# Warm-up, mask and GpSimd's order of splits in the head of an attention layer in three-product fp32r

### Which function is being tuned?

```python
output = einsum('bni,io->bno', x, weight)
q = einsum('bni,io->bno', x, wq)
k = einsum('bni,io->bno', x, wk)
alpha = einsum('bno,bmo->bnm', q, k)
alpha = maximum(alpha, 0.0) * (adj != 0)
alpha = softmax(alpha, axis=1)
y = layernorm(x + einsum('bnm,bmo->bno', alpha, output))   # over the features, eps 1e-5
```

### What was edited?

Eight warm-up matmuls instead of six. In unit 0, VectorE makes the mask of group 0 after all four low parts of q. ScalarE makes both parts of x_hi of group 2 after the high parts of S, and both of T's high parts of group 2 after element 1. GpSimd goes from s, s, s, s, x, x, t, (inverse deviation), t, (inverse deviation) to x, t, s, t, (inverse deviation), s, s, (inverse deviation), s, x, with the low parts of S in the order in which the products use them (products 6, 7, 5, 3). TensorE waits for each of them at its own product.

```diff
--- before.py
+++ after.py
@@ -14,7 +14,7 @@
 PACK = 4
 HALF = P // 2
 EPS = 1e-5
-WARM_UP = 6
+WARM_UP = 8
 RING = 7
 COLS = 8
 SCRATCH = 1024
@@ -394,15 +394,21 @@
                         pe.wait_ge(u2_done, nth(u, 0))
                 if k == 6:
                     if j == 0:
-                        pe.wait_ge(s_lo_done, 4)
+                        if u == 1:
+                            pe.wait_ge(s_lo_done, 1)
                         for g in UNITS[u]:
                             wait_t_lo(pe, g, 0)
                     else:
                         pe.wait_ge(u3_done, nth(u, 0))
-                if k == 7 and j == 1:
-                    pe.wait_ge(c22_done, nth(u, 0))
+                if k == 7:
+                    if j == 1:
+                        pe.wait_ge(c22_done, nth(u, 0))
+                    elif u == 1:
+                        pe.wait_ge(s_lo_done, 2)
                 if k == 5:
                     if j == 0:
+                        if u == 1:
+                            pe.wait_ge(s_lo_done, 3)
                         for g in UNITS[u]:
                             wait_t_lo(pe, g, 1)
                     else:
@@ -414,6 +420,8 @@
                         pe.wait_ge(c12_done, nth(u, 0))
                 if k == 3:
                     if j == 0:
+                        if u == 1:
+                            pe.wait_ge(s_lo_done, 4)
                         for g in UNITS[u]:
                             wait_x_lo(pe, g, 1)
                     else:
@@ -588,6 +596,8 @@
                     split_q0(3)
                     split_s(2)
                     split_s(3)
+                    split_x(2, 0)
+                    split_x(2, 1)
                 else:
                     before = elements(u - 1)
                     more = u < LAST
@@ -623,10 +633,8 @@
                     split_probs(E)
                     split_v(E)
                     if u == 0 and e == 1:
-                        split_x(2, 0)
-                        split_x(2, 1)
-                    if u == 0 and e > 1:
-                        split_t(2, e - 2)
+                        split_t(2, 0)
+                        split_t(2, 1)
                     if 0 < u < LAST - 1 and 4 <= e < 6:
                         split_x(2 * u + 2, e - 4)
                     if 0 < u < LAST - 1 and e >= 6:
@@ -677,7 +685,7 @@
                                         ALU.subtract).then_inc(c_lo_done, 1)
 
             def split_s(n):
-                pool.wait_ge(s_hi_done, n + 1)
+                pool.wait_ge(s_hi_done, 4)
                 nc.gpsimd.tensor_tensor(s_lo[:, n, :, :], s_sum[:, n, :, :], f32(s_hi[:, n, :, :]),
                                         ALU.subtract).then_inc(s_lo_done, 1)
 
@@ -700,14 +708,16 @@
                     split_t(1, 1)
                     for n in range(4):
                         sum_t(2, n)
-                    for n in range(4):
-                        split_s(n)
                     split_x(2, 0)
+                    split_t(2, 0)
+                    split_s(S_AT[6])
+                    split_t(2, 1)
+                    inverse_deviation(here[0])
+                    split_s(S_AT[7])
+                    split_s(S_AT[5])
+                    inverse_deviation(here[1])
+                    split_s(S_AT[3])
                     split_x(2, 1)
-                    split_t(2, 0)
-                    inverse_deviation(here[0])
-                    split_t(2, 1)
-                    inverse_deviation(here[1])
                     continue
                 before = elements(u - 1)
                 more = u < LAST
@@ -894,9 +904,9 @@
                     sum_s(2, 0, 2, a11, a21, ALU.subtract)
                     sum_s(3, 2, 3, a12, s_sum[:, 1, :, :], ALU.subtract)
                     split_q0(1)
-                    make_mask(0)
                     split_q0(2)
                     split_q0(3)
+                    make_mask(0)
                 else:
                     before = elements(u - 1)
                     residual(before[-2])
```

### What did one profiled run look like?

One profiled execution on the slowest core, in us unless ns is written; L12 is line 12 of the kernel. 1 busy time (PEld: TensorE's weight loads), 2 busy tenths in 40 slices (PEclk: granted clock), 3 DMA queues, 4 the chain that ended last, 5 costly groups with the idle time before them and its releaser, 6 DMA issues.

```text
span 886.8 us, 13884 instructions
## 1 busy us (share of the span) xinstructions
PE 871.1 (98%) x4898; PEld 784.9 (89%) x4898; DVE 720.0 (81%) x1590; ACT 495.3 (56%) x948; POOL 655.9 (74%) x481
## 2 busy tenths in 40 slices
PE   9999999999999999999999999999999999999996
PEld 5879989898898989989898898989989898898996
DVE  3887878889787888878878787887878878788775
ACT  5554655646565564654646556464664646556454
POOL 3998696877868778697877868778687786968530
PEclk9999999999999999999999999999999999999999
DMA  8151533525243351533616334252533616334141
GB/s 307 36 190 49 181 98 107 186 65 196 97 133 129 105 193 60 167 98 105 201 51 204 103 114 149 95 189 73 166 96 107 202 49 191 119 101 162 40 140 48
DMA packets 46869, 113.10 MB, mean 128 GB/s; under 512 B 5200, under 2 KB 5200, under 8 KB 42576
## 3 DMA queue, kind: packets, MB, share of 16 engines
q1 hardware_dynamic: 46800, 112.22, 38.7%
HBM read 78.64 MB, written 33.55 MB: 127 GB/s over the span
## 4 chain that ended last, share of the span: by engine, by line
PE 89%; DVE 5%; POOL 3%; ACT 1%; issue 1%; DMA 0%; ACTq 0%; DVEq 0%; POOLq 0%
PE vs_psum L439 26%; PE vs_psum L430 19%; PE vs_psum L455 18%; PE q_psum L430 14%; PE out_psum L465 10%; DVE probs_lo L828 2%; POOL t_sum L665 1%; DVE v_lo L833 1%; ACT v_hi L529 1%; POOL t_lo L670 1%; DVE alpha L810 1%; POOL s_lo L681 1%; POOL x_lo L641 1%; DVE neg_max L817 0%; PE out_psum L352 0%
## 5 line engine op out<-in xcount | busy, mean ns | idle before, releaser
L641 POOL TENSOR_TENSOR x_lo<-xT_raw,x_hi 128x1024 fp32r<-128x1024 f32 x62 | 149.4, 2421 | 83.8 <-ACT x_hi L502 65.1
L546 ACT ACTIVATE x_rows<-x_rows,shift,rstd 128x512 f32<-128x512 f32 x128 | 102.7, 815 | 167.6 <-DVE shift L858 163.4
L670 POOL TENSOR_TENSOR t_lo<-t_sum,t_hi 128x1024 fp32r<-128x1024 f32 x62 | 150.2, 2433 | 47.7 <-ACT t_hi L510 47.7
L439 PE MATMUL vs_psum<-moving_hi,x_hi 128*128 128x384 f32 x512 | 171.9, 336 | 0.0
L439 PE MATMUL vs_psum<-moving_hi,x_lo 128*128 128x384 f32 x512 | 171.6, 335 | 0.0
L439 PE MATMUL vs_psum<-moving_lo,x_hi 128*128 128x384 f32 x512 | 171.6, 335 | 0.0
L455 PE MATMUL vs_psum<-moving_hi,x_hi 128*128 128x256 f32 x512 | 143.9, 281 | 1.5 <-DVE moving_lo L876 1.5
L455 PE MATMUL vs_psum<-moving_hi,x_lo 128*128 128x256 f32 x512 | 144.5, 282 | 0.0
L455 PE MATMUL vs_psum<-moving_lo,x_hi 128*128 128x256 f32 x512 | 144.3, 282 | 0.0
L687 POOL TENSOR_TENSOR rstd<-var_eps,minus_half 128x1 f32<-128x1 f32 x128 | 73.7, 576 | 79.2 <-DVE var_eps L853 79.2
L676 POOL TENSOR_TENSOR moving_lo<-tmp,moving_hi 128x512 fp32r<-128x512 f32 (+1 forms) x96 | 119.4, 1267 | 11.4 <-ACT moving_hi L523 11.4
(11 more groups left out here) (117 smaller groups left out, 2057.6 us busy)
## 6 DMA issues: line engine op xcount, KB each, us to landing
xT_raw<-xT SPq DMA_DIRECT2D x32, 1024.0 KB, 5.7
x_rows<-rows SPq DMA_DIRECT2D x128, 256.0 KB, 3.9
y_rows<-x_rows SPq DMA_DIRECT2D x128, 256.0 KB, 2.9
adj<-adjT SPq DMA_DIRECT2D x32, 256.0 KB, 4.4
wqk_raw<-wqkT SPq DMA_DIRECT2D x4, 512.0 KB, 5.2
w_raw<-w SPq DMA_DIRECT2D x1, 1024.0 KB, 10.2
```

The source lines that it names most:

```text
L439: mm = nc.tensor.matmul(vs_psum[:, E % 2, V0:V0 + LEFT], data[:, slot, i, E % PACK, :], mov[:, i, 0:3, :], start=(n == 0), stop=(n == 3 * ...
L546: nc.scalar.activation(x_rows[:, E % RING, :], x_rows[:, E % RING, :], ACT.Identity, bias=shift[:, c:c + 1], scale=rstd[:, c:c + 1]).then_ ...
L641: nc.gpsimd.tensor_tensor(x_lo[:, g % 3, 2 * part:2 * part + 2, :, :], xT_raw[:, 2 * part:2 * part + 2, :, :], f32(x_hi[:, g % 3, 2 * part ...
L670: nc.gpsimd.tensor_tensor(t_part(t_lo, u, g, 2 * part), t_sum[:, 2 * part:2 * part + 2, :, :], f32(t_part(t_hi, u, g, 2 * part)), ALU.subt ...
```

### How long did it take before?

| | |
|---|---|
| Time, median of 3 runs | 888.25 us (886.18 to 888.44) |
| Profiled execution: its time, its span | 888.66 us, 886.8 us |
| TensorE, matmuls | 871.1 us busy, 98% |
| VectorE | 720.0 us, 81% |
| GpSimd | 655.9 us, 74% |
| ScalarE | 495.3 us, 56% |
| Load of one group into `xT_raw` (1 MB), issue to landing | 5.7 us, median of 32 |
| Granted TensorE clock, 0 to 800 us | 1.00 |

### What was expected?

After the head TensorE was taken to bound the kernel, busy 98% of the span. The terms -3.2 + 4.2 - 1.0 summed to 0, and some tenths less; forecast 887.5 us, range 884.8 to 890.0 us.

### Faster or slower?

New time over old: 1.0028, so close to no change.

The changed kernel took 890.13 us (median of 9 runs, 889.49 to 891.04), the kernel before 887.99 us (9 runs, 886.18 to 888.70). The ratio is 1.0028, with a 95% interval of 1.0018 to 1.0038: slower by 2.1 us or, by the ratio, 2.5 us. It is clear of noise, a little less than 0.3%, and 0.13 us above the range that was forecast.

The account below looks back on a forecast made before the run.

Parts of the forecast that it names:

- The waits that go: TensorE's waits in the first 52 us for the low part of q (1.5 us) and T's low part of group 2 (1.7 us) vanish.
- The late load: Group 3's x, fetched after GpSimd's x_lo of group 2 at 54.84 us, lands at 60.5 us; later waits cost 4.2 us.
- the term of -1.0 us for the clock: In the head, two extra warm-up matmuls fill a 0.87 us gap; TensorE's clock may rise earlier, saving 1 us on average.
- the sum of zero: Whole kernel: -3.2 us of waits, +4.2 us from the late load, -1.0 us of clock, together 0.
- the gains: Waits of 3.2 us gone and 1.0 us of clock; the kernel takes 884 us if the load is early enough.
- some tenths less of time: On top of the sum: some tenths of a us saved where GpSimd meets less of VectorE.
- The rival for a slower kernel: GpSimd's delay of 3.8 us is passed on to unit 2 in full, giving 892 us; slower had chance 0.07.

### Why was the prediction wrong?

**The main cause.** The changed kernel took 890.13 us instead of 887.99 us because the load of group 3's x was issued 5.4 us later: at 54.49 us instead of 49.13 us. The transfer waits until both halves of x_lo of group 2 are made, and the change put the second half last in GpSimd's queue. With that one call moved back up and all else as changed, the kernel took 886.03 us instead of 890.13 us (3.8 us less by the ratios to the kernel before); with that one call moved back in the kernel before, it took 890.37 us against 887.38 us beside it. In GpSimd's old order (the four low parts of S first), all else as changed, the same call was worth 1.3 us (889.38 against 888.04 us). That was forecast, but its net size was not: the prediction had it cancelled.

**The waits that go.** The prediction said that 1.5 us of waiting for the low part of q and 1.7 us for T's low part would go. They went: the changed kernel's list of TensorE's waits has neither. But waits of 0.8 and 2.5 us at attend (the product of probabilities and v) in unit 0, which the prediction didn't have, stood there instead.

**The late load.** It said that x_lo of group 2, made last, would end at 54.84 us, the data be there at 60.5 us, and the last split of c end near 74.0 us. Measured were 54.42, 60.04 and 73.75 us. It said, too, that the 3.2 us come back as later waits and about 1.0 us more. At the end of the scores of element 4 the kernel was 1.27 us behind the one before. This step held within about half a microsecond at each point. In its 3.2 us it held less: only 1.3 us of waiting stood in front of the late data (0.64 and 0.66 us), as the waits at attend had come before them.

**The step that failed: the term of -1.0 us for the clock in the sum of zero.** The prediction took 1.0 us off because the two warm-up matmuls would raise the clock earlier. In the profiled run the first four rows did take 1.99 us instead of 3.78 us, and the projection of q began at 16.49 us instead of 18.78 us, 2.3 us ahead. (That this is the clock is read from the time of a row, which halves with no wait between; the granted clock in the profile stands at 1.00 from 4 to 8 us in both kernels.) But the load hangs on GpSimd, and TensorE's own lead is worth nothing in front of a wait for it. GpSimd began its ten operations of unit 0 that end in x_lo 1.32 us ahead (35.86 instead of 37.18 us), then stood idle for 0.96 us until VectorE had the variance for the first inverse deviation, and had 0.4 us left when x_lo ended (54.42 us, where the prediction had worked out 54.84 us without any lead). So the term measured 0.4 us along this chain. The times show no more: the changed kernel took 890.29 us (889.35 to 890.44) with six warm-up matmuls and 890.13 us (889.49 to 891.04) with eight. In the kernel before the term stays open: the two matmuls alone gave 886.54 us against 887.38 us, a ratio of 0.9994 whose interval (0.9985 to 1.0004) holds 1. That the matmuls cause the earlier rise isn't shown either: the changed kernel with six had it too (2.07 us), and the kernel before with eight had it only in part (3.22 us).

**What the gains were worth without the late load.** The prediction put them at 4.2 us (3.2 us of waits and 1.0 us of clock), and the kernel at 884 us if the load were early enough. With the one call moved up the load went out at 43.76 us, earlier than in the kernel before, and the kernel took 886.03 us against 887.38 us: 1.4 us. TensorE then waited at attend for 0.86 and 1.29 us in unit 0 and for 0.81 us in unit 1, in place of the waits that had gone. So the cost of the late load, as far as the one call measures it here, was forecast well (4.2 us, against 3.8 to 4.1 us), and the gains were not.

**What was not in the sum.** The rest of the way, from 1.27 to 1.97 us, is one operation of VectorE: the low part of the probabilities of element 4 took 1.89 us instead of 1.18 us in the chain. The rows of VectorE and GpSimd in the changed kernel:

```profile
77.35 1.91 DVE L838 SCALAR_TENSOR_TENSOR probs_lo<-exps,inv_sum,probs_hi 128x128 fp32r<-128x128 f32 x1
...
74.38 4.74 POOL L649 TENSOR_TENSOR x_lo<-xT_raw,x_hi 128x1024 fp32r<-128x1024 f32 x2 [0.63 <-DVE moving_lo L813]
```

VectorE's operation ends 0.14 us after the second of GpSimd's two. In all eight profiles (the two kernels and six variants of them) it ends 0.14 to 0.15 us after it, whatever its own length (0.93 to 1.92 us), so its length is set by GpSimd's end. It isn't the late load alone that puts the two so: with the one call moved up it took 1.91 us too.

**Where the lead in unit 0 went.** The prediction expected GpSimd to meet less of VectorE, and some tenths less of time. It was the other way. The timeline of VectorE in the changed kernel:

```profile
34.75 2.23 DVE L770 TENSOR_TENSOR x_lo<-xT_raw,x_hi 128x1024 fp32r<-128x1024 f32 x1
36.91 2.49 DVE L838 SCALAR_TENSOR_TENSOR probs_lo<-exps,inv_sum,probs_hi 128x128 fp32r<-128x128 f32 x1
39.32 0.68 DVE L843 TENSOR_TENSOR v_lo<-vs_psum,v_hi 128x512 fp32r<-128x512 f32 x1
39.92 2.79 DVE L770 TENSOR_TENSOR x_lo<-xT_raw,x_hi 128x1024 fp32r<-128x1024 f32 x1
...
44.48 1.85 DVE L838 SCALAR_TENSOR_TENSOR probs_lo<-exps,inv_sum,probs_hi 128x128 fp32r<-128x128 f32 x1
```

and of GpSimd beside it:

```profile
35.86 3.38 POOL L649 TENSOR_TENSOR x_lo<-xT_raw,x_hi 128x1024 fp32r<-128x1024 f32 x1
39.20 2.44 POOL L678 TENSOR_TENSOR t_lo<-t_sum,t_hi 128x1024 fp32r<-128x1024 f32 x1
41.59 2.27 POOL L689 TENSOR_TENSOR s_lo<-s_sum,s_hi 128x512 fp32r<-128x512 f32 x1
...
47.13 0.55 POOL L695 TENSOR_TENSOR rstd<-var_eps,minus_half 128x1 f32<-128x1 f32 x1 [0.96 <-DVE var_eps L863]
```

In the kernel before, the four of these VectorE operations that read two SBUF inputs took 2.23, 1.38, 1.71 and 0.65 us: there GpSimd was at four short operations of 1.5 us each until 43.30 us, beside the first two and the start of the third; here it is at operations of 2.3 us and more. VectorE's operation of 36.91 us ends at 39.40 us, just after GpSimd's has ended at 35.86 + 3.38 = 39.24 us. The one of 39.92 us ends at 42.71 us, 1.1 us after GpSimd's `t_lo` has ended, and now it is GpSimd's `s_lo` that takes 2.27 us, where its like took 1.3 us later on. The Trainium skill, in "SBUF — State Buffer", section "SBUF: two separate sides", says that a VectorE instruction with two SBUF inputs and a GpSimd instruction that reads SBUF exclude each other for the whole of an instruction. The rows agree with it: `v_lo`, which reads one of its inputs from PSUM, takes 0.68 us in both. TensorE waited 0.8 and 2.5 us for these results, and its granted clock was then 0.57 in 48 to 52 us, that is, near the lower of its two levels (0.50 is 1.2 GHz, 1.00 is 2.4 GHz). GpSimd's wait of 0.96 us in the last row, too, is for VectorE's results, and it lies on the way to the load.

**Did that cost the time?** In part at most. With GpSimd's old order and the load kept late, these waits and the fall of the clock were gone, and the kernel took 889.38 us. That is still 0.14% slower than the kernel before (0.04 to 0.24%), where the changed kernel was 0.28% slower (0.18 to 0.38%). So up to half of the loss may have gone with these waits, and the two intervals overlap; the load, at 52.83 us, was 1.66 us less late in that order as well. The wait for the late data grew from 0.6 to 3.3 us. With the load early in that order the kernel took 888.04 us, 1.3 us less. How the 4.1 us of the one call in the changed kernel divide between the load and the shorter wait in unit 0 (1.29 us instead of 2.50 us, and no fall of the clock) can't be settled: moving the call changes both.

**The rival for a slower kernel** was GpSimd's delay of 3.8 us, from the late load, passed on to unit 2 in full: 892 us. It wasn't: GpSimd's delay of 3.3 us at the splits of c (65.76 against 62.49 us) had become 2.0 us at the next group's x_lo (74.38 against 72.37 us), and TensorE reached unit 2 2.0 us late.

### What carries over to other kernels?

When an operation is moved back in a queue, look for what starts when it ends. A transfer into the buffer that it reads last is easily overlooked, since the queue that issues it is nowhere near the bound engine; here 5.4 us of it outweighed 3.2 us of waits taken from the bound engine. And a gain ahead of such a point must not be added to the sum: in front of a wait that another chain sets, it only makes the wait longer. Only what the other chain gains comes through: in two profiles of the changed kernel (with eight and with six warm-up matmuls) whose GpSimd began 1.23 us apart, the load went out 1.21 us apart.

### What did the runs show of the hardware?

The same head, with the same six warm-up matmuls, ran its first four rows of float32 products in 3.78, 2.02 and 2.07 us in three kernels; with eight, five kernels had 3.22 and four times 1.89 to 1.99 us. The granted clock in the profile stands at 1.00 in all of them from 4 to 8 us, so it is from the times that one reads it: when TensorE's clock rises at the start differs from one execution to the next, and one profile is no evidence of what a warm-up brings. The Trainium skill, in "TensorE: Matmul & The Clock Gate", section "What's actually happening", calls the number of slow matmuls at the start run-variable. These rows agree.

A wait of about 3 us can cost the bound engine nearly as much again. After 3.0 us of idle time, twelve matmuls took 5.49 us instead of 2.72 us, with a granted clock of 0.51; after 3.3 us, the clock was 0.67 and then 0.50. With GpSimd's old order and the load early, TensorE waited 3.1 us, and in the profiled execution the clock stayed at 1.00; nine other executions of it, without a trace, were 1.15 to 2.62 us slower, with a mean granted clock of 0.993 to 0.996 instead of 0.998.

A VectorE operation can take six times as long beside GpSimd. The low part of the probabilities (128x128, two inputs in SBUF) took 0.33 us at its shortest and 0.93 to 1.92 us beside GpSimd's x_lo of 128x1024, in eight profiles each time ending 0.14 to 0.15 us after it.
